# Sparse experts of a vision tower: second feature chunk of two hidden tiles in one 128-row weight load, second layer in rounded halves, gates of all experts beside the identity

## The chip, the cores and the metric

The kernel runs on the eight NeuronCores of one Trainium2 chip. Each core takes 8 of the 64 images and all of the weights; the cores exchange nothing. The metric is the device time of the slowest core, in microseconds (us). Each core has TensorE (PE, matrix products; PEld is its weight load), VectorE (DVE), ScalarE (ACT), GpSimd (POOL) and SyncE (SP, which issues the DMA transfers).

## What is computed

A four-layer tower over 64 images, 38 tokens each of 192 features. The change touches the feed-forward part of layer 2 alone, a mixture of experts with two choices per token and a capacity:

```python
logits = einsum('gsd,de->gse', xg, w_router); probs = softmax(logits)
gate, idx = top_k(probs, 2)
prio = cumsum(one_hot(idx)) * one_hot(idx) - 1          # place in the expert's queue
dispatch = one_hot(prio_se, C)                           # C = 95, 304 tokens a group
combine = dispatch * gate_se[..., None]
expert_in = einsum('gsec,gsd->egcd', dispatch, xg)
h = relu(einsum('egcd,edf->egcf', expert_in, wi))        # 192 -> 768
expert_out = einsum('egcf,efd->egcd', h, wo)             # 768 -> 192
out = einsum('gsec,egcd->gsd', combine, expert_out)
```

## The kernel before

The program is a row of stages, one per layer part; every engine waits for the others at the end of each (`Stages.end`). A core holds 304 tokens, as three tiles of 128, 128 and 48 rows (`TILES`, `ROWS`). The stage of the sparse experts is `SparseExperts` (L1758). Its head routes: DVE builds `sent`, a 0/1 matrix of tokens against the 8 x 95 places, and PE gathers the tokens of all experts with it (L1820) into two PSUM banks per half of the experts; ACT copies them to `x` (L1897). The 192 features are cut into a chunk of 128 rows and one of 64; the second chunk is padded to 128 rows with zeros (L1783).

Then comes a loop over eight experts e. What is ordered is written out by hand, and each engine takes its instructions in the order of its program:

- PE: `turn(0)`, `first(0)`, then for each e `turn(e+1)`, `first(e+1)`, `second(e)`, `combine(e-1)`. `turn` transposes `sent` by a product with the identity (three products, L1833) and fetches the gate of each place (three more, of two columns, L1836). `first` is the first layer: six hidden tiles of 128, each with both feature chunks (L1854, L1855), three tiles in each of two PSUM banks (group g of the expert; banks 0 and 1 are used again by the next expert, which waits for `h1_in`). `second` is the second layer in plain f32 (L1864). `combine` adds the gated result back to the tokens (L1874). A plain f32 product is two instructions in the trace, one of type float32r (a rounded f32) is one.
- ACT: the ReLU of each group from PSUM to `hid` (L1905), and the release of the weight slot to SP after `y1_sum`.
- DVE: `back(e)` sums the gate (L1945) and copies the transposed matrix (L1946, 304 columns); `result(e)` multiplies the second layer's output by the gate and splits it into a rounded part and a rest (L1955, L1956). The order is `back(0)`, then for each e `back(e+1)`, `result(e)`.

The weights of an expert lie in one of five slots and are loaded by SP (L436) as slots come free. `wait(name, k)` waits until event k of that semaphore; `ch.do` issues an instruction and waits for its end.

Of the kernel before, what the change touches and what calls it, by code (L numbers as in the profile page):

```python
# [27 lines left out]
AX_X = mybir.AxisListType.X  # L28

P = 128  # L30
# [32 lines left out]
SLOTS = 5  # L63
# [72 lines left out]
SPARSE_ROUNDED = TILES * (EXPERTS * CAPACITY + 2 * DIM) + P + TILES * EXPERTS * 2 + 2 * TOKENS + 2 * 2 * DIM  # L136
# [25 lines left out]
D_BANK = (4, 2)  # L162

# [3 lines left out]
def build(nc, spec, t_in, out):  # L167
    with ExitStack() as ctx:
# [49 lines left out]
        class Carve:  # L218
# [3 lines left out]
            def __call__(self, rows, *dims):  # L222
# [4 lines left out]
                if len(dims) > 1:  # L227
# [14 lines left out]
                  "norm_in norm_out factor_in factor_spread w_ready q_split q_sum q_in lists_turned lists_in lists_spread squares_spread v_expanded a_in scanned weighed reduced z_ready").split()  # L242
# [1515 lines left out]
        class SparseExperts(Routing):  # L1758
            def __init__(self, acc):
                c = Carve(sparse_mem)  # L1760
                super().__init__(1, acc, c)
                self.rank = c(P, TILES, EXPERTS)
                self.running = c(EXPERTS, 2, TOKENS)
                self.chosen = bank[0:EXPERTS, 4:6, 0:TOKENS]
                exact = Carve(sparse_rounded)
                self.sent, self.x_high, self.x_low = exact(P, TILES, EXPERTS, CAPACITY), exact(P, TILES, DIM), exact(P, TILES, DIM)
                self.ident, self.gate_halves = exact(P, P), exact(P, TILES, EXPERTS, 2)
                self.back = [exact(CAPACITY, TOKENS) for _ in range(2)]
                self.y = [exact(CAPACITY, 2, DIM) for _ in range(2)]
                self.slot_gate = [c(CAPACITY, 1) for _ in range(2)]  # L1770
                self.x = c(P, 2, EXPERTS * CAPACITY)
                self.hid = [c(P, FT, CAPACITY) for _ in range(2)]
                self.n0 = WTE_CH + EXPERTS
                self.half = EXPERTS // 2 * CAPACITY

            def weights(self, e):
                x = slot[(self.n0 + e) % SLOTS]
                return x[:, 0:W1_COLS].rearrange("p (k n) -> p k n", k=2), x[:, W1_COLS:].rearrange("p (f n) -> p f n", f=FT)

            def pool(self, pool, ch):  # L1780

                rows = staged[:, :].rearrange("p (t e) -> p t e", e=DIM)
                ch.step(nc.gpsimd.memset(self.x[:, 1, :], 0.0))  # L1783
# [7 lines left out]
                ch.do(nc.gpsimd.tensor_copy(self.ident.bitcast(F32R), ident))  # L1791

                pool.wait_ge(cnt("d_ready").sem, cnt("d_ready").done(0))
                ch.do(nc.gpsimd.tensor_copy(self.gate_halves[:, :, :, 0].bitcast(F32R), self.gates3))
                nc.gpsimd.tensor_tensor(self.gate_halves[:, :, :, 1].bitcast(F32R), self.gates3, self.gate_halves[:, :, :, 0],
                                        ALU.subtract).then_inc(cnt("dg_ready").sem, 1)

            def pe(self, pe):
# [26 lines left out]
                def turn(e):  # L1825
                    if e == 0:
                        wait("dg_ready", 0)
                    if e >= 2:
                        wait("d_in", e - 2)

                    r32 = lambda x: x.bitcast(F32R)
                    for t in range(TILES):
                        nc.tensor.matmul(bank[0:CAPACITY, D_BANK[e % 2], t * P:t * P + ROWS[t]], r32(self.sent[:, t, e, :]), r32(self.ident[:, 0:ROWS[t]]),  # L1833
                                         start=True, stop=True)
                    for t in range(TILES):
                        last = nc.tensor.matmul(bank[0:CAPACITY, D_BANK[e % 2], TOKENS:TOKENS + 2], r32(self.sent[:, t, e, :]), r32(self.gate_halves[:, t, e, :]),  # L1836
                                                start=(t == 0), stop=(t == TILES - 1))
                    last.then_inc(C["turned_d"].sem, 1)

                def first(e):  # L1840
                    w1 = self.weights(e)[0]
                    pe.wait_ge(*loaded(self.n0 + e))
                    if e == 0:
                        wait("xd_in", 1)
                    if e == EXPERTS // 2:
                        wait("xd_in", 3)
                    slots = slice(e * CAPACITY, (e + 1) * CAPACITY)
                    for g in range(2):
                        n = 2 * e + g
                        if n >= 2:  # L1850
                            wait("h1_in", n - 2)
                        for f in range(3 * g, 3 * g + 3):
                            out_ = bank[:, n % 2, f % 3 * CAPACITY:(f % 3 + 1) * CAPACITY]
                            nc.tensor.matmul(out_, w1[:, 0, f * P:(f + 1) * P], self.x[:, 0, slots], start=True, stop=False)  # L1854
                            last = nc.tensor.matmul(out_, w1[:, 1, f * P:(f + 1) * P], self.x[:, 1, slots], start=False, stop=True)  # L1855
                        last.then_inc(C["h1_sum"].sem, 1)

                def second(e):
                    w2 = self.weights(e)[1]
# [29 lines left out]
            def act(self, act):  # L1889
# [3 lines left out]
                self.exp_act(act, self.lg)  # L1893
                for half in range(2):
                    for k, width in enumerate((KA, KB)):
                        wait("xd_sum", 2 * half + k)
                        nc.scalar.activation(self.x[0:width, k, half * self.half:(half + 1) * self.half], bank[0:width, 6 * half + k, 0:self.half],  # L1897
                                             ACT.Copy).then_inc(C["xd_in"].sem, 1)
                for e in range(EXPERTS):
                    if e >= 2:  # L1900
                        wait("y1_sum", e - 2)
                    for g in range(2):
                        n = 2 * e + g
                        wait("h1_sum", n)
                        nc.scalar.activation(self.hid[e % 2][:, 3 * g:3 * g + 3, :], bank[:, n % 2, 0:3 * CAPACITY].rearrange("p (f n) -> p f n", f=3),  # L1905
                                             ACT.Relu).then_inc(C["h1_in"].sem, 1)
                    if e >= 1:
                        wait("y1_sum", e - 1)
                        act.sem_inc(slot_freed[(self.n0 + e - 1) % SLOTS], 1)
                wait("y1_sum", EXPERTS - 1)  # L1910
                act.sem_inc(slot_freed[(self.n0 + EXPERTS - 1) % SLOTS], 1)

            def dve(self, dve, ch):
# [27 lines left out]
                def back(e):  # L1941
                    wait("turned_d", e)
                    if e >= 2:
                        wait("done_sum", e - 2)
                    ch.step(V.tensor_reduce(self.slot_gate[e % 2], bank[0:CAPACITY, D_BANK[e % 2], TOKENS:TOKENS + 2], AX_X, ALU.add))  # L1945
                    V.tensor_copy(self.back[e % 2].bitcast(F32R), bank[0:CAPACITY, D_BANK[e % 2], 0:TOKENS]).then_inc(C["d_in"].sem, 1)  # L1946

                def result(e):
# [5 lines left out]
                    y, (high, low) = bank[0:CAPACITY, 3, 0:DIM], (self.y[e % 2][:, part] for part in range(2))  # L1954
# [757 lines left out]
def lay_out(i):  # L2712
# [52 lines left out]
    def expert_rows(w1, w2):  # L2765
        w1, w2 = w1.transpose(0, 2, 1), w2.transpose(0, 2, 1)
        rest = np.concatenate([w1[:, KA:], w1[:, KA:]], 1)
        return np.concatenate([w1[:, :KA], rest, w2.reshape(EXPERTS, FT, P, DIM).transpose(0, 2, 1, 3).reshape(EXPERTS, P, -1)], 2)
# [16 lines left out]
                                   expert_rows(swap(a["L2_ffn_wi"]), swap(a["L2_ffn_wo"])),  # L2785
# [18 lines left out]
```

## Time and profile before

| | us |
|---|---|
| runs: lowest / median / highest of 3 | 674.04 / 700.94 / 702.41 |
| the profiled execution, its own time | 669.68 |
| its span on the slowest core (core 4) | 667.9 |
| spans of the eight cores | 664.4 to 667.9 |
| head of the sparse stage (about) | 398 to 417 |
| loop over the sparse experts | 417.07 to 465.6 |

The profile is one execution, read on its slowest core. Busy times of PE are modelled at the ends of matmuls, so what a product costs in a stream is read from the distance between starts. The granted clock is 1.00 at 2.4 GHz and 0.50 at 1.2 GHz.

### The profile page before, as it was taken

What the parts mean: (1) busy time and instruction counts of PE and PEld (TensorE: products, weight loads), DVE (VectorE), ACT (ScalarE), POOL (GpSimd) and SP (SyncE); (2) the same over time, 40 slices, a digit from 0 to 9 for tenths busy, and PEclk for the clock granted to TensorE, in tenths of its full rate; (3) what the DMA queues carried; (4) which work ended last, traced back from release to release, by engine and by line L of the source; (5) the groups of instructions that cost most, each with busy time, mean ns of one, the idle gap of its engine ahead of it and who ended that gap; (6) DMA issues with size and microseconds to landing.
All of it is one profiled execution on the core that took longest, in us unless ns stands there. A gap on an engine that the chain in (4) does not pass through costs nothing.

```text
span 667.9 us, 9337 instructions; the slowest of 8 cores (664.4 to 667.9 us)
## 1 busy us (share of the span) xinstructions
PE 544.1 (81%) x3446; PEld 423.2 (63%) x3471; DVE 453.3 (68%) x840; ACT 302.3 (45%) x607; POOL 115.5 (17%) x144
## 2 busy tenths in 40 slices
PE   5543683947989899998767788998889989989996
PEld 3212383923576799964556545997467745679996
DVE  2369784265757999747599965123688557579985
ACT  1364664253027777447465511111324332577771
POOL 0000000002330000034177722000243205100000
PEclk9757577878999999998977799999979999999999
DMA  8999599999500244510000000377100000004200
GB/s 259 286 342 319 168 300 341 346 338 341 189 1 2 83 166 166 176 73 1 0 1 0 1 0 1 103 248 263 50 2 1 1 1 1 1 1 166 83 1 15
DMA packets 9390, 80.82 MB, mean 121 GB/s; under 512 B 1281, under 2 KB 1826, under 8 KB 2466
## 3 DMA queue, kind: packets, MB, share of 16 engines
q1 hardware_dynamic: 9346, 80.23, 35.7%
q8 instruction: 28, 0.46, 0.3%
q14 instruction: 16, 0.13, 0.1%
HBM read 80.00 MB, written 0.23 MB: 120 GB/s over the span
## 4 chain that ended last, share of the span: by engine, by line
PE 40%; DVE 26%; issue 11%; DMA 10%; POOL 5%; ACT 5%; ACTq 1%; DVEq 1%; SPq 1%; PEldq 0%; POOLq 0%; PEld 0%
DMA slot<-in_wte 10%; PE bank L1616 8%; PE bank L1582 8%; DVE arena L2393 5%; PE bank L301 3%; PE bank L1864 2%; POOL arena L591 2%; DVE wte_parts L484 2%; PE bank L1854 2%; PE bank L690 2%; PE bank L1855 2%; POOL arena L1191 2%; DVE wide L1726 2%; DVE arena L2375 1%; PE bank L366 1%
## 5 line engine op out<-in xcount | busy, mean ns | idle before, releaser
L301 PE MATMUL bank<-resident 128*128 128x512 bf16 (+1 forms) x380 | 100.5, 398 | 28.8 <-POOL rounded L2101 9.3
L301 PEld LDWEIGHTS bank<-resident 128*128 128x128 bf16 x405 | 38.2, 103 | 76.5 <-POOL rounded L2101 14.6
L1616 PE MATMUL bank<-split_mem 128*128 128x304 f32 x480 | 73.6, 302 | 7.7 <-DVE split_mem L1737 3.9
L1582 PE MATMUL bank<-split_mem 128*128 128x304 f32 x480 | 74.9, 304 | 1.0 <-ACT wide L1659 1.0
L1616 PEld LDWEIGHTS bank<-split_mem 128*128 128x128 f32 x480 | 68.4, 188 | 9.1 <-DVE split_mem L1547 4.8
L1582 PEld LDWEIGHTS bank<-split_mem 128*128 128x128 f32 x480 | 69.1, 188 | 1.8 <-ACT wide L1659 1.4
L463 ACT ACTIVATE slot<-slot 128x896 f32<-128x896 f32 x45 | 42.2, 938 | 26.8 <-DMA slot<-in_wte 25.3
L484 DVE TENSOR_REDUCE wte_parts<-slot 128x3 f32<-128x2688 f32 x12 | 35.3, 2948 | 16.9 <-DMA slot<-in_wte 16.7
L1737 DVE TENSOR_TENSOR split_mem<-wide,split_mem 128x608 fp32r<-128x608 f32 x48 | 37.9, 790 | 9.5 <-ACT split_mem L1648 9.0
L2115 POOL TENSOR_TENSOR arena<-arena 128x608 f32<-128x608 f32 x24 | 35.6, 1485 | 16.5 <-DVE arena L2375 11.8
L1726 DVE TENSOR_TENSOR wide<-wide,bank 128x608 f32<-128x608 f32 x48 | 37.4, 779 | 0.0
L2393 DVE TENSOR_TENSOR_SCAN arena<-arena,bank 128x304 f32<-128x304 f32 x48 | 34.7, 765 | 1.7 <-ACT arena L2301 1.7
L1659 ACT ACTIVATE wide<-bank,rest 128x304 f32<-128x304 f32 x48 | 24.0, 512 | 13.3 <-PE bank L1582 11.4
L1659 ACT ACTIVATE wide<-bank,late 128x304 f32<-128x304 f32 x48 | 23.9, 512 | 13.2 <-PE bank L1582 11.4
L325 ACT ACT_TABLE_LOAD x17 | 21.8, 1283 | 16.8 <-DMA resident<-in_resident 10.5
L1648 ACT ACTIVATE split_mem<-wide 128x608 fp32r<-128x608 f32 x32 | 22.6, 707 | 13.0 <-DVE wide L1726 12.7
L1540 DVE TENSOR_TENSOR split_mem<-slot,split_mem 128x1536 fp32r<-128x1536 f32 x16 | 28.0, 1752 | 0.3
L595 POOL MEMSET zT<- 1x304 f32 x2 | 0.7, 346 | 155.0 <-DVEq L2426 149.4
L2301 ACT ACTIVATE arena<-bank 128x296 f32<-128x296 f32 x48 | 17.3, 412 | 15.9 <-PE bank L2205 15.9
L1945 DVE TENSOR_REDUCE sparse_mem<-bank 95x1 f32<-95x2 f32 x8 | 1.2, 155 | 33.9 <-PE bank L1874 27.1
L1389 ACT ACTIVATE arena<-arena 128x608 f32<-128x608 f32 x12 | 8.5, 711 | 34.4 <-DVE arena L1322 34.4
L1525 ACT ACTIVATE split_mem<-slot 128x1536 fp32r<-128x1536 f32 x16 | 23.7, 1482 | 0.9 <-DVEq L2426 0.7
(364 smaller groups left out, 1160.2 us busy)
## 6 DMA issues: line engine op xcount, KB each, us to landing
slot<-in_wte SPq DMA_DIRECT2D x27, 1344.0 KB, 17.0
slot<-in_experts SPq DMA_DIRECT2D x24, 1344.0 KB, 7.0
late<-in_late SPq DMA_DIRECT2D x1, 3360.0 KB, 23.7
late<-in_wo SPq DMA_DIRECT2D x1, 1728.0 KB, 24.9
slot<-in_wte SPq DMA_DIRECT2D x3, 448.0 KB, 17.3
rest<-in_rest SPq DMA_DIRECT2D x1, 1281.0 KB, 18.8
arena<-in_patches SPq DMA_DIRECT2D x1, 912.0 KB
arena<-in_w_emb SPq DMA_DIRECT2D x1, 576.0 KB
```

Of the source, the lines that this page charges most:

```text
L301: nc.tensor.matmul(bank[:, b, first:], constants[:, 0:P], constants[:, first:], start=True, stop=True)
L463: last = nc.scalar.activation(x[:, self.j, :], x[:, self.j, :], ACT.Copy, accum_out=wte_parts[:, self.j, self.c:self.c + 1])
L484: nc.vector.tensor_reduce(wte_parts[:, :, c:c + 1], table_chunk(c), AX_X, ALU.add).then_inc(slot_freed[c % SLOTS], 1)
L1525: nc.scalar.activation(self.w1_high[e % 2].bitcast(F32R), self.raw(e)[0], ACT.Copy).then_inc(cnt("w1_high").sem, 1)
L1540: nc.vector.tensor_tensor(self.w1_low[e % 2].bitcast(F32R), self.raw(e)[0], self.w1_high[e % 2], ALU.subtract).then_inc(low.sem, 1)
L1582: last = nc.tensor.matmul(bank[:, n % 4, 0:TOKENS], r32(w), r32(x), start=(i == 0), stop=(i == len(pairs) - 1))
L1616: last = nc.tensor.matmul(bank[:, y, 0:TOKENS], r32(w2[:, f, own:own + P]), r32(x), start=(e == 0 and f == 0 and i in (0, 3)), stop=(e == ...
L1659: nc.scalar.activation(self.hid[e % 2][:, f, :], bank[:, n % 4, 0:TOKENS], ACT.Gelu, bias=self.b1[:, n:n + 1]).then_inc(self.h_ready.sem, 1)
L1726: product = V.tensor_tensor(self.hid[b][:, part], self.hid[b][:, part], gate, ALU.mult)
L1737: V.tensor_tensor(self.hid_low[b][:, part].bitcast(F32R), self.hid[b][:, part], self.hid_high[b][:, part], ALU.subtract).then_inc(self.hid ...
L2115: nc.gpsimd.tensor_tensor(self.weighed[n % 2].rearrange("p (t n) -> p n t", n=STATE), st, self.qb[:, :, img * SEQ:(img + 1) * SEQ], ALU.mu ...
L2393: last = V.tensor_tensor_scan(self.state[n % STATES][:, half * GT:(half + 1) * GT], self.decay[b][:, half * GT:(half + 1) * GT], bank[:, 2 ...
```

## The change

- `turn`: identity and the gates of all experts (both halves, 16 columns) lie side by side in `turning`, one copy per token tile. Three products of 144 columns replace six. `back` sums the expert's own two columns over three tiles and copies 3 x 128 columns.
- `first`: the 64-row second chunks of two hidden tiles lie above one another in one 128-row weight block (packed on the host). The block meets a moving operand of 2 x 95 columns, `x_pair`, whose two blocks hold the features in the upper or lower 64 rows and zeros elsewhere. Per expert three such products and six of the first chunk replace twelve. Groups are now four and two tiles. ACT fills `x_pair` with two copies per half in place of one; POOL zeroes 1520 columns in place of 760.
- `second`: ACT rounds the weights (`w2_high`, 1152 columns), DVE makes the rest (`w2_low`). ACT's ReLU now writes the rounded hidden values, DVE the rest (`hidden_low`). Per tile PE does one float32r product of 384 columns (high times high and low) and one of 192 (low times high). `result` first adds the two halves of PSUM (a copy and an addition more).
- Waits: `first` of the next expert waits for DVE's `sparse_low` where it waited for ACT's `h1_in`. DVE's order is `w2_low(0)`, `back(0)`, then for each e `hidden_low(e)`, `w2_low(e+1)`, `result(e)`, `back(e+1)`. DVE releases the weight slot, after `hidden_low`.

```diff
-                self.ident, self.gate_halves = exact(P, P), exact(P, TILES, EXPERTS, 2)
-                self.back = [exact(CAPACITY, TOKENS) for _ in range(2)]
+                self.turning = exact(P, TILES, P + 2 * EXPERTS)
+                self.back = [exact(CAPACITY, TPAD) for _ in range(2)]
...
                 def turn(e):
...
                     for t in range(TILES):
-                        nc.tensor.matmul(bank[0:CAPACITY, D_BANK[e % 2], t * P:t * P + ROWS[t]], r32(self.sent[:, t, e, :]), r32(self.ident[:, 0:ROWS[t]]),
-                                         start=True, stop=True)
-                    for t in range(TILES):
-                        last = nc.tensor.matmul(bank[0:CAPACITY, D_BANK[e % 2], TOKENS:TOKENS + 2], r32(self.sent[:, t, e, :]), r32(self.gate_halves[:, t, e, :]),
-                                                start=(t == 0), stop=(t == TILES - 1))
+                        last = nc.tensor.matmul(bank[0:CAPACITY, D_BANK[e % 2], t * n:(t + 1) * n], r32(self.sent[:, t, e, :]), r32(self.turning[:, t, :]),
+                                                start=True, stop=True)
...
                         if n >= 2:
-                            wait("h1_in", n - 2)
-                        for f in range(3 * g, 3 * g + 3):
-                            out_ = bank[:, n % 2, f % 3 * CAPACITY:(f % 3 + 1) * CAPACITY]
-                            nc.tensor.matmul(out_, w1[:, 0, f * P:(f + 1) * P], self.x[:, 0, slots], start=True, stop=False)
-                            last = nc.tensor.matmul(out_, w1[:, 1, f * P:(f + 1) * P], self.x[:, 1, slots], start=False, stop=True)
+                            wait("sparse_low", n - 2)
+                        for pair in SPARSE_PAIRS[g]:
+                            at = pair % 2 * 2 * CAPACITY
+                            nc.tensor.matmul(bank[:, n % 2, at:at + 2 * CAPACITY], rest[:, pair * P:(pair + 1) * P],
+                                             self.x_pair[:, e].rearrange("p a b -> p (a b)"), start=True, stop=False)
+                            for k in range(2):
+                                f = 2 * pair + k
+                                last = nc.tensor.matmul(bank[:, n % 2, at + k * CAPACITY:at + (k + 1) * CAPACITY], w1[:, f * P:(f + 1) * P], self.x[:, slots],
+                                                        start=False, stop=(k == 1))
...
                 def second(e):
-                    wait("h1_in", 2 * e + 1)
+                    wait("sparse_low", 2 * e + 1)
+                    wait("w2s_low", e)
                     if e:
                         wait("y_in", e - 1)
                     for f in range(FT):
-                        last = nc.tensor.matmul(bank[0:CAPACITY, 3, 0:DIM], self.hid[e % 2][:, f, :], w2[:, f, :], start=(f == 0), stop=(f == FT - 1))
+                        nc.tensor.matmul(bank[0:CAPACITY, 3, 0:2 * DIM], r32(self.hid[e % 2][:, f, :]), r32(w2[:, f, :]), start=(f == 0), stop=False)
+                        last = nc.tensor.matmul(bank[0:CAPACITY, 3, DIM:2 * DIM], r32(self.hid_low[e % 2][:, f, :]), r32(w2[:, f, 0:DIM]), start=False, stop=(f == FT - 1))
...
             def act(self, act):
+                w2_high(0)
                 for half in range(2):
...
+                    for k in range(2):
+                        last = nc.scalar.activation(self.x_pair[k * KB:(k + 1) * KB, own, k, :], bank[0:KB, 6 * half + 1, 0:self.half].rearrange("p (e n) -> p e n", n=CAPACITY), ACT.Copy)
+                w2_high(1)
                 for e in range(EXPERTS):
                     if e >= 2:
                         wait("y1_sum", e - 2)
+                        w2_high(e)
...
             def dve(self, dve, ch):
...
+                def w2_low(e):
+                    wait("w2s_high", e)
+                    V.tensor_tensor(self.w2[e % 2][:, :, DIM:].bitcast(F32R), self.weights(e)[2], self.w2[e % 2][:, :, 0:DIM], ALU.subtract).then_inc(C["w2s_low"].sem, 1)
+
+                def hidden_low(e):
+                    for g in range(2):
+                        n, own = 2 * e + g, SPARSE_TILES[g]
+                        wait("h1_in", n)
+                        V.scalar_tensor_tensor(self.hid_low[e % 2][:, own, :].bitcast(F32R), bank[:, n % 2, 0:(own.stop - own.start) * CAPACITY].rearrange("p (f n) -> p f n", n=CAPACITY), 0.0,
+                                               self.hid[e % 2][:, own, :], ALU.max, ALU.subtract).then_inc(C["sparse_low"].sem, 1)
+                    wait("w2s_low", e)
+                    dve.sem_inc(slot_freed[(self.n0 + e) % SLOTS], 1)
...
                 def result(e):
...
+                    ch.do(V.tensor_copy(y, bank[0:CAPACITY, 3, 0:DIM]))
+                    ch.do(V.tensor_tensor(y, y, bank[0:CAPACITY, 3, DIM:2 * DIM], ALU.add))
                     ch.do(V.tensor_scalar(high.bitcast(F32R), y, self.slot_gate[e % 2], None, ALU.mult))
                     V.scalar_tensor_tensor(low.bitcast(F32R), y, self.slot_gate[e % 2], high, ALU.mult, ALU.subtract).then_inc(C["y_in"].sem, 1)
 
+                w2_low(0)
                 back(0)
                 for e in range(EXPERTS):
+                    hidden_low(e)
+                    if e + 1 < EXPERTS:
+                        w2_low(e + 1)
+                    result(e)
                     if e + 1 < EXPERTS:
                         back(e + 1)
-                    result(e)
```

## Rows read from the trace of the kernel before

**Rows 1.** Busy time by stretch, the loop: PE, PEld, DVE, ACT, POOL, granted clock, DMA
```profile
417.00:466.00 49.00, 46.58 (x386) 45.98 (x384) 10.76 (x34) 8.49 (x19) 0.00 (x0) 1.00 0.58 200
```
**Rows 2.** Timeline of PE, one expert of eight: start, length, what [idle before, releaser]
```profile
428.57 2.12 PE L1864 MATMUL bank<-slot,sparse_mem 128*95 128x192 f32 x12
430.39 0.90 PE L1874 MATMUL bank<-sparse_rounded 95*128 95x192 f32 x6
431.13 0.35 PE L1833 MATMUL bank<-sparse_rounded 128*95 128x128 f32 x3
431.32 0.39 PE L1836 MATMUL bank<-sparse_rounded 128*95 128x2 f32 x3
431.58 0.44 PE L1854 MATMUL bank<-sparse_mem,slot 128*128 128x95 f32 x2
...
434.31 2.12 PE L1864 MATMUL bank<-slot,sparse_mem 128*95 128x192 f32 x12
```
**Rows 3.** Timeline of PE, entry and exit of the loop
```profile
415.70 1.53 PE L1820 MATMUL bank<-sparse_rounded 128*128 128x380 f32 x8
417.07 0.35 PE L1833 MATMUL bank<-sparse_rounded 128*95 128x128 f32 x3
...
420.70 0.44 PE L1854 MATMUL bank<-sparse_mem,slot 128*128 128x95 f32 x2
...
461.54 2.16 PE L1864 MATMUL bank<-slot,sparse_mem 128*95 128x192 f32 x12 [1.56 <-DVE sparse_rounded L1956]
...
464.75 0.84 PE L1874 MATMUL bank<-sparse_rounded 95*128 95x192 f32 x6 [0.45 <-DVE sparse_rounded L1956]
```
**Rows 4.** Timeline of DVE, the last experts and the end of the loop
```profile
460.16 0.46 DVE L1946 CAST sparse_rounded<-bank 95x304 fp32r<-95x304 f32 x1
460.54 0.40 DVE L1955 TENSOR_SCALAR sparse_rounded<-bank,sparse_mem 95x192 fp32r<-95x192 f32 x1
460.98 0.41 DVE L1956 SCALAR_TENSOR_TENSOR sparse_rounded<-bank,sparse_mem,sparse_rounded 95x192 fp32r<-95x192 f32 x1
...
465.63 0.87 DVE L1965 TENSOR_TENSOR h<-h,bank 128x192 f32<-128x192 f32 x3 [1.03 <-PE bank L1874]
```
**Rows 5.** Groups of DVE by shape: busy us, mean ns of one, idle before
```profile
L408 DVE COPY h<-bank 128x192 f32<-128x192 f32 x2 | 0.7, 358 | 7.9 <-PE bank L423 7.9
L1965 DVE TENSOR_TENSOR h<-h,bank 128x192 f32<-128x192 f32 x2 | 0.6, 352 | 1.0 <-PE bank L1874 1.0
L286 DVE TENSOR_SCALAR staged<-h,mean_var,rstd 128x192 f32<-128x192 f32 x12 | 4.0, 376 | 0.2
L786 DVE SCALAR_TENSOR_TENSOR arena<-bank,rest 96x304 f32<-96x304 f32 x4 | 2.1, 530 | 3.4 <-PE bank L701 3.1
L1540 DVE TENSOR_TENSOR split_mem<-slot,split_mem 128x1536 fp32r<-128x1536 f32 x16 | 28.0, 1752 | 0.3
```
**Rows 6.** ACT group by shape; timelines of ACT and POOL, head of the stage
```profile
L1533 ACT ACTIVATE split_mem<-slot 128x1152 fp32r<-128x1152 f32 x16 | 18.5, 1157 | 0.0
...
417.27 0.48 ACT L1897 ACTIVATE sparse_mem<-bank 64x380 f32<-64x380 f32 x1 [0.53 <-PE bank L1820]
...
411.87 0.79 POOL L1794 CAST sparse_rounded<-gates 128x24 fp32r<-128x24 f32 x1 [9.14 <-DVE sparse_rounded L1938]
```
**Rows 7.** DMA issues of the page: count, KB each, us to landing
```profile
slot<-in_experts SPq DMA_DIRECT2D x24, 1344.0 KB, 7.0
```
**Rows 8.** Busy time by stretch, as rows 1: layer 2's attention; the loop's end
```profile
350.00:360.00 10.00, 7.22 (x35) 5.86 (x37) 10.00 (x16) 5.26 (x17) 7.65 (x8) 0.76 0.00 0
...
460.00:470.00 10.00, 6.44 (x38) 4.51 (x39) 5.72 (x23) 3.18 (x5) 0.86 (x4) 1.00 0.81 277
```
**Rows 9.** Timeline of PE: layer 2's attention, then products at 1.2 GHz in layer 3
```profile
344.00 0.39 PE L301 MATMUL bank<-resident 128*128 128x512 bf16 x1 [1.75 <-POOL rounded L2101]
...
350.85 0.39 PE L301 MATMUL bank<-resident 128*128 128x512 bf16 x1 [1.89 <-POOL rounded L2101]
...
488.88 2.90 PE L1232 MATMUL bank<-late,arena 96*114 96x192 f32 x8
```

More of the change, by code:

```diff
@@ L1777, in weights @@
                 x = slot[(self.n0 + e) % SLOTS]
-                return x[:, 0:W1_COLS].rearrange("p (k n) -> p k n", k=2), x[:, W1_COLS:].rearrange("p (f n) -> p f n", f=FT)
+                return x[:, 0:HIDDEN], x[:, HIDDEN:HIDDEN + HIDDEN // 2], x[:, W1_COLS:].rearrange("p (f n) -> p f n", f=FT)
             def pool(self, pool, ch):
                 rows = staged[:, :].rearrange("p (t e) -> p t e", e=DIM)
-                ch.step(nc.gpsimd.memset(self.x[:, 1, :], 0.0))
+                ch.step(nc.gpsimd.memset(self.x_pair, 0.0))
                 for t in range(TILES):
@@ L1893, in act, with w2_high @@
                 self.exp_act(act, self.lg)
+                def w2_high(e):
+                    act.wait_ge(*loaded(self.n0 + e))
+                    nc.scalar.activation(self.w2[e % 2][:, :, 0:DIM].bitcast(F32R), self.weights(e)[2], ACT.Copy).then_inc(C["w2s_high"].sem, 1)
+                w2_high(0)
                 for half in range(2):
[L1895 to L1898, printed above, removed]
+                    wait("xd_sum", 2 * half)
+                    nc.scalar.activation(self.x[:, half * self.half:(half + 1) * self.half], bank[:, 6 * half, 0:self.half], ACT.Copy).then_inc(C["xd_in"].sem, 1)
+                    wait("xd_sum", 2 * half + 1)
+                    own = slice(half * EXPERTS // 2, (half + 1) * EXPERTS // 2)
+                    for k in range(2):
+                        last = nc.scalar.activation(self.x_pair[k * KB:(k + 1) * KB, own, k, :], bank[0:KB, 6 * half + 1, 0:self.half].rearrange("p (e n) -> p e n", n=CAPACITY), ACT.Copy)
+                    last.then_inc(C["xd_in"].sem, 1)
+                w2_high(1)
                 for e in range(EXPERTS):
@@ L1901, in act @@
                         wait("y1_sum", e - 2)
+                        w2_high(e)
                     for g in range(2):
-                        n = 2 * e + g
+                        n, own = 2 * e + g, SPARSE_TILES[g]
                         wait("h1_sum", n)
-                        nc.scalar.activation(self.hid[e % 2][:, 3 * g:3 * g + 3, :], bank[:, n % 2, 0:3 * CAPACITY].rearrange("p (f n) -> p f n", f=3),
+                        nc.scalar.activation(self.hid[e % 2][:, own, :].bitcast(F32R), bank[:, n % 2, 0:(own.stop - own.start) * CAPACITY].rearrange("p (f n) -> p f n", n=CAPACITY),
                                              ACT.Relu).then_inc(C["h1_in"].sem, 1)
[L1907 to L1911, printed above, removed]
             def dve(self, dve, ch):
@@ L1944, in back @@
                         wait("done_sum", e - 2)
-                    ch.step(V.tensor_reduce(self.slot_gate[e % 2], bank[0:CAPACITY, D_BANK[e % 2], TOKENS:TOKENS + 2], AX_X, ALU.add))
-                    V.tensor_copy(self.back[e % 2].bitcast(F32R), bank[0:CAPACITY, D_BANK[e % 2], 0:TOKENS]).then_inc(C["d_in"].sem, 1)
+                    turned = bank[0:CAPACITY, D_BANK[e % 2], 0:TILES * (P + 2 * EXPERTS)].rearrange("p (t n) -> p t n", t=TILES)
+                    ch.step(V.tensor_reduce(self.slot_gate[e % 2], turned[:, :, P + 2 * e:P + 2 * e + 2], AX_XY, ALU.add))
+                    V.tensor_copy(self.back[e % 2].bitcast(F32R).rearrange("p (t n) -> p t n", t=TILES), turned[:, :, 0:P]).then_inc(C["d_in"].sem, 1)
+                def w2_low(e):
[3 more added lines that the diff above has]
+                    for g in range(2):
+                        n, own = 2 * e + g, SPARSE_TILES[g]
+                        wait("h1_in", n)
[3 more added lines that the diff above has]
+                    dve.sem_inc(slot_freed[(self.n0 + e) % SLOTS], 1)
                 def result(e):
```

32 lines of the change are left out of this document (20 added, 12 removed).

## The prediction

> **What bounds the stage now.** I first took the table of busy time by stretch, to see which engine fills the loop over the sparse experts: PE is busy 46.58 of 49.00 us at the full clock, DVE 10.76, ACT 8.49 [rows 1]. Next comes PE's timeline over one expert, to see whether anything stops it. From one `second` to the next (428.57 to 434.31) its groups follow one another without idle time: 1.82 us of second layer, 0.74 of `combine`, 0.45 of `turn`, 2.73 of first layer, 5.74 in all [rows 2]. So the loop runs at PE's pace, DVE and ACT wait for it, and PE itself waits only at the end, 1.56 us before the last second layer [rows 3]. The loop begins at 417.07 and its last product ends at about 465.6 [rows 3, 4]. A change of PE's work is worth its full size only as long as PE stays the bound; so the second thing to read is what the new work costs on DVE and where it stands in DVE's order.
>
> **PE's work per expert.** Distances between starts are the prices.
> - `turn`: six products took 0.45; the first three took 0.19 at up to 128 columns, the second three 0.26 at two columns [rows 2]. Three of 144 columns lie between; I take 0.25, a gain of 0.20.
> - `first`: twelve of the 24 instructions stay, at 2.73/24 = 0.114, so 1.37. The six others carry 190 columns; the nearest row is the f32 product of 192 columns, 1.82/12 = 0.152 [rows 2], so 0.91. Sum 2.28, a gain of 0.45.
> - `second`: the wide float32r product is nearest to L1820, 380 columns, eight of which start from 415.70 until `turn` follows at 417.07, 0.17 apart [rows 3]. The narrow one, 192 columns, lies between 0.123 (0.74/6, `combine`, with wider weights) and 0.095 (0.19/3 for 128 columns, scaled) [rows 2]; its 95 weight columns are those of the second row, so I take 0.10. 6 x (0.17 + 0.10) = 1.62, a gain of only 0.20: as the f32 product already streams 192 columns per instruction at 0.152, the rounded halves save little.
> - `combine` stays at 0.74.
>
> PE's sum is 4.89 against 5.74. If PE remained the bound, eight experts would give back 8 x 0.85 = 6.8 us.
>
> **DVE's work per expert.** `result` becomes a copy from PSUM (0.36), an addition (0.35), a scaling (0.38) [rows 5] and the old last step (0.41), each waiting for the one before with a gap of 0.04 [rows 4]: 1.62. `back` copies 384 columns; L1946 took 0.46 for 304 [rows 4], and 80 columns at 1.04 ns (from 352 ns for 192 and 1752 for 1536 [rows 5]) add 0.08; with the small sum ahead, which the copy overlaps, I take 0.62. `hidden_low`: 530 ns for 304 columns [rows 5] gives 0.61 for the group of 380 and 0.41 for that of 190. `w2_low`, 1152 columns: 1752 ns less 384 x 1.04 gives 1.35. In all 4.6 us a step. DVE is not full, so its busy time alone decides nothing. Its order does.
>
> **The new chain.** `first(e+2)` writes the banks that `hidden_low(e+1)` reads, and it now waits for that instruction, where it waited for ACT. On DVE `hidden_low(e+1)` is queued behind `result(e)` and `back(e+1)`, and `result(e)` waits for `second(e)`, though the hidden values of e+1 were finished before `second(e)` began. So PE can't start the next first layer until DVE has gone through all of it:
>
> second 1.62, and 0.16 until its last product is out (0.90 against 0.74 for `combine` [rows 2]); result 1.62; back and the first group of `hidden_low` 0.62 + 0.61, less 0.14 because an instruction that doesn't depend on its forerunner starts 0.07 before that one ends (460.54 against 460.62 [rows 4]); DVE to PE 0.14 (about 461.40 to 461.54 [rows 3, 4]); first 2.28. Sum 6.91 against 5.74, +1.17 an expert. Of this PE idles 2.02; `combine` and `turn` hide in DVE's part, `w2_low` (1.35) under first and second (3.90).
>
> By the Trainium skill (TensorE: Matmul & The Clock Gate, its table of specifications) VectorE takes its instructions as a strict first-in first-out queue, and only TensorE can draw weight loads forward; by that rule `hidden_low` can't pass, and the trace agrees, with L1955 behind L1946 as in the program.
>
> **Entry and exit.** At entry ACT has one copy more and `w2_high(1)` ahead of the first ReLU: 417.27 + 2 x 0.48 + 1.16 [rows 6] = 419.4; ReLU of 380 columns 0.48, `hidden_low` 0.61, crossings: `first(1)` starts near 420.7, where it did before [rows 3]. From there six steps of 6.91 bring `first(7)` to 462.2. Then 2.28 + 1.78 + 1.62 + 1.09 + 0.34 (second group of `hidden_low`) + 0.14 lead to `second(7)` at 469.4, and 1.78 + 1.62 + 0.14 + 0.84 (last `combine` [rows 3]) to the end at 473.8, against 465.6: **+8.2 us**.
>
> **What costs nothing.** POOL's longer zeroing and wider identity copy (about 1.3 us together, if they scale with columns) lie in the 9.14 us in which it waits for DVE [rows 6]; without that cover the gates would come later by this much. `w2_high(0)` lies in ACT's wait ahead of the gather, `w2_low(0)` in DVE's wait for `turn(0)`; uncovered they would cost 1.16 and 1.35 once. The slots are freed about when they were and a load lands in 7.0 us [rows 7], a fifth of the five experts that lie ahead; SP has nothing else behind it. A later `w2_high(e)` waits on ACT for `second(e-2)`; behind it stands only the ReLU of e, some 3 us later.
>
> **The clock.** PE has had no such gaps in this loop. The nearest rows are in layer 2's attention, where PE idles 1.75 and 1.89 us, 6.85 us apart [rows 9], and the granted clock averages 0.76, a mixture of 2.4 and 1.2 GHz, while DVE is full [rows 8]. After one gap of 1.56 us at the end of this loop it stayed 1.00 [rows 3, 8]. At 1.2 GHz eight f32 products of 192 columns took 2.90 us [rows 9], at 2.4 GHz twelve took 2.12 [rows 2]: about double. Ends: no fall, 0; a mean clock of 0.75 as in the attention, 3.90 x (1/0.75 - 1) = 1.3 a step, seven steps, +9.1. The gap of 2.02 is nearer to the gaps that lost the clock. But there DVE keeps the rhythm at 6.85, while here every fall lengthens its own step and shifts the next gap. I take four steps of seven: **+5.2 us**. By the Trainium skill (the same page, Why this matters for your kernels) gaps of such a length between bursts should leave the clock up; the trace of the attention disagrees. By that rule the sum would be +8.2, the second case below.
>
> **Sum.** 669.7 + 8.2 + 5.2 = 683.1, or +2.0%. That is on the level of the profiled execution (669.68, span 667.9). The runs shown lie higher: 674.04, and a median of 700.94, 4.7% above the profile, which nothing in this stage explains. If the changed kernel's runs fall on the median's level, the same +2.0% reads about 715.
>
> **The cases.**
> 1. Chain with some falls of the clock, 679 to 688: 0.60. About half lies over 2%.
> 2. Chain, clock up all through: 677.9 (+1.2%): 0.17. For it: the 1.56 us gap at 1.00.
> 3. Chain with a fall in every step: 687 to 690: 0.14, slower by over 2%. For it: the attention's rows.
> 4. Not slower. DVE's part of the chain (result, back, `hidden_low`, crossings: 3.01 plus 0.16) turns out short. From 2.0 down the step is no longer than the old 5.74; at 1.0 it hides behind `combine` and `turn`, PE is the bound with 4.89, and the time is 669.7 - 6.8 = 663. Against it: four dependent DVE steps of 192 columns have their own rows at 0.35 to 0.42. 0.05.
> 5. The rounded halves don't stream as cheaply as counted. At the f32 price (0.30 and 0.15) `second` takes 2.7, +1.1 on every step, about 692. Against it: L1820 at 0.17. 0.04, slower.
>
> A measurement of this kernel can tell about 2% from no change; that is 13.4 us, right where case 1 lies. Faster by over 2%: 0.02 (more than case 4 gives). Within 2%: 0.17 + 0.30 + 0.03 = 0.50. Slower: 0.30 + 0.14 + 0.04 = 0.48. The likeliest case with its price bounds is 675 to 690. Since the time may be taken on either level, the range goes from 675 to 719; below lies case 4, above most of case 5.
>
> **What would show it.** Right: PE idle before L1854's successor (the pair product of `first`), about 2 us per expert, released by DVE's `hidden_low`; steps of 6.9 us where the clock is 1.00 and up to 1.5 more where it falls; PE busy near 4.9 a step; granted clock under 1.00 in the loop on several cores; no shift before 420.7 or after the stage. Wrong: a step near 4.9 with no idle time (case 4), `second` over 2 us at 1.00 (case 5), ReLU or `w2_low` as releaser.

## The result and the profile after

| | us |
|---|---|
| changed kernel, median of 4 runs (lowest to highest) | 687.03 (685.87 to 689.79) |
| before, beside it, median of 4 runs (lowest to highest) | 687.49 (671.19 to 702.41) |
| ratio, 95% interval | 1.022 (1.0155 to 1.0285) |
| the same kernel later, median of 6 runs | 687.11 |
| its ratio, 95% interval | 1.019 (1.0147 to 1.0233) |
| span of the profiled execution, slowest core (core 7) | 684.7 |
| loop over the sparse experts on that core | 421.90 to 482.45 |

The two medians in the table can't be set against each other: two of the four runs of before were disturbed, so the ratio is taken over 674.04 and 671.19 alone. The changed kernel is slower by about 2%: both intervals lie clear above 1, and both take in 1.02, so whether it is more or less than 2% isn't told.

The table of busy time by stretch (PE, PEld, DVE, ACT, POOL, granted clock, DMA) on the slowest core: the whole loop, which answers to [rows 1], and four parts of it.

```profile
421.90:482.50 60.60, 44.86 (x313) 42.60 (x311) 30.60 (x72) 17.04 (x27) 0.00 (x0) 0.92 0.51 182
...
425.00:430.00 5.00, 4.33 (x33) 4.13 (x33) 2.21 (x5) 1.31 (x3) 0.00 (x0) 1.00 0.75 275
432.00:442.00 10.00, 8.09 (x39) 7.78 (x39) 4.01 (x11) 1.98 (x3) 0.00 (x0) 0.66 0.32 124
442.00:450.00 8.00, 6.61 (x39) 6.40 (x39) 3.48 (x9) 1.99 (x3) 0.00 (x0) 0.79 0.49 174
450.00:457.00 7.00, 4.96 (x39) 4.75 (x39) 4.14 (x11) 1.98 (x3) 0.00 (x0) 1.00 0.56 198
```

It took 48.5 us before, on every core; now it takes 60.6 here and 57.4 to 60.6 on the eight cores. PE is busy for less of it than before (44.86 against 46.58, part of it at the lower clock), and DVE for almost three times as long (30.60 against 10.76). The next rows are PE's timeline on that core: the starts of two early steps, then one step in full where the clock is up. They answer to [rows 2].

```profile
432.19 0.97 PE L1856 MATMUL bank<-sparse_mem,slot 128*128 128x190 f32 x2 [2.49 <-DVE sparse_rounded L1971]
...
442.14 0.89 PE L1856 MATMUL bank<-sparse_mem,slot 128*128 128x190 f32 x2 [1.86 <-DVE sparse_rounded L1971]
...
450.62 0.56 PE L1856 MATMUL bank<-sparse_mem,slot 128*128 128x190 f32 x2 [1.87 <-DVE sparse_rounded L1971]
451.02 0.58 PE L1860 MATMUL bank<-sparse_mem,slot 128*128 128x95 f32 x4
...
452.92 0.39 PE L1871 MATMUL bank<-sparse_rounded 128*95 128x384 f32 x1
453.15 0.25 PE L1872 MATMUL bank<-sparse_rounded 128*95 128x192 f32 x1
...
454.55 0.79 PE L1882 MATMUL bank<-sparse_rounded 95*128 95x192 f32 x6
455.18 0.40 PE L1838 MATMUL bank<-sparse_rounded 128*95 128x144 f32 x3
457.44 0.56 PE L1856 MATMUL bank<-sparse_mem,slot 128*128 128x190 f32 x2 [1.86 <-DVE sparse_rounded L1971]
```

L1856 and L1860 are the first layer (the paired product, the products of the first chunk), L1871 and L1872 the second, L1882 `combine`, L1838 `turn`. The last step is 457.44 - 450.62 = 6.82 us against 5.74. PE's own work in it fell to 2.30 + 1.63 + 0.63 and about 0.24 for `turn`, but ahead of the next step's paired product (457.44) PE is idle for 1.86 us, and what ends that time is L1971, `hidden_low`. DVE's timeline over the same step shows what stands ahead of it:

```profile
454.75 0.35 DVE L1983 COPY sparse_mem<-bank 95x192 f32<-95x192 f32 x1 [2.75 <-PE bank L1872]
455.14 0.35 DVE L1984 TENSOR_TENSOR sparse_mem<-sparse_mem,bank 95x192 f32<-95x192 f32 x1
455.53 0.32 DVE L1985 TENSOR_SCALAR sparse_rounded<-sparse_mem 95x192 fp32r<-95x192 f32 x1
455.88 0.41 DVE L1986 SCALAR_TENSOR_TENSOR sparse_rounded<-sparse_mem,sparse_rounded 95x192 fp32r<-95x192 f32 x1
456.21 0.15 DVE L1960 TENSOR_REDUCE sparse_mem<-bank 95x1 f32<-95x6 f32 x1
456.29 0.54 DVE L1961 CAST sparse_rounded<-bank 95x384 fp32r<-95x384 f32 x1
456.75 0.80 DVE L1971 SCALAR_TENSOR_TENSOR sparse_rounded<-bank,sparse_rounded 128x380 fp32r<-128x380 f32 x2
457.47 1.34 DVE L1965 TENSOR_TENSOR sparse_rounded<-slot,sparse_rounded 128x1152 fp32r<-128x1152 f32 x1
```

DVE idles 2.75 us until the second layer is out (L1872), then goes through the four steps of `result` (L1983 to L1986), the two of `back` (L1960, L1961), and only then `hidden_low` (L1971, both groups in one line). L1965 is `w2_low`. The chain goes round: first layer 2.30, second layer until DVE starts 1.83, `result` to its end 1.54, `back` and the first group of `hidden_low` until PE starts 1.15.

Not every step is that short. From 432.19 to 442.14 a step takes 9.95 us, the next 8.48, the rest 6.82. The granted clock averages 0.66 and 0.79 there, a mixture of 2.4 and 1.2 GHz, and the two instructions of a paired product take 0.97 and 0.89 where they take 0.56 at 2.4 GHz. These are two falls and not one: microsecond by microsecond the granted clock is 0.50 from 432 to 438, 1.00 from 439 to 442, and 0.50 again from 443 to 445. The first fall follows the longest wait, 2.49 us: `first(2)` has no `combine` ahead of it that would shorten it. All eight cores show a step of 8.4 to 9.95 us at this place, and the five slowest loops (60.4 to 60.6) have a second of 8.4 to 8.5. The two loops of 58.7 have their second fall at the end, behind the wait for `second(7)` (2.28 us on core 1), and it costs them 1.3 us.

### The profile page after: what moved, and what is told of

It is laid out like the page before. It is cut to its first block, busy times and chain, and to the rows that moved or that the text cites. A ratio compares the mean times of both kernels' runs of the same rounds, so it can differ in the third digit from the quotient of the medians.

```text
span 684.7 us, 9272 instructions; the slowest of 8 cores (674.4 to 684.7 us)
## 1 busy us (share of the span) xinstructions
PE 545.2 (80%) x3399; PEld 418.0 (61%) x3399; DVE 475.3 (69%) x880; ACT 312.7 (46%) x617; POOL 116.3 (17%) x144
## 4 chain that ended last, share of the span: by engine, by line
PE 42%; DVE 20%; issue 12%; DMA 12%; POOL 6%; ACT 4%; SPq 1%; DVEq 1%; ACTq 0%; POOLq 0%; PEldq 0%; PEld 0%
DMA slot<-in_wte 12%; PE bank L1584 9%; PE bank L1618 9%; PE bank L303 4%; DVE arena L2427 3%; POOL arena L593 2%; POOL arena L1193 2%; DVE wte_parts L486 2%; PE bank L692 2%; PE bank L1856 2%; PE bank L1860 2%; PE bank L1871 1%; DVE arena L2409 1%; PE bank L368 1%; PE bank L669 1%
## 5 line engine op out<-in xcount | busy, mean ns | idle before, releaser
L303 PE MATMUL bank<-resident 128*128 128x512 bf16 (+1 forms) x405 | 108.1, 404 | 29.8 <-POOL rounded L2135 11.5
L1618 PE MATMUL bank<-split_mem 128*128 128x304 f32 x480 | 74.3, 304 | 6.4 <-DVE split_mem L1739 3.8
L1584 PE MATMUL bank<-split_mem 128*128 128x304 f32 x480 | 77.2, 310 | 1.0 <-ACT wide L1661 1.0
L1618 PEld LDWEIGHTS bank<-split_mem 128*128 128x128 f32 x480 | 69.5, 190 | 7.4 <-issue 4.3
L1584 PEld LDWEIGHTS bank<-split_mem 128*128 128x128 f32 x480 | 71.2, 194 | 1.8 <-ACT wide L1661 1.5
L486 DVE TENSOR_REDUCE wte_parts<-slot 128x3 f32<-128x2688 f32 x12 | 35.3, 2952 | 18.7 <-DMA slot<-in_wte 18.5
L1661 ACT ACTIVATE wide<-bank,rest 128x304 f32<-128x304 f32 x48 | 24.3, 514 | 15.5 <-PE bank L1584 13.4
L327 ACT ACT_TABLE_LOAD x17 | 21.8, 1283 | 12.7 <-DMA resident<-in_resident 12.4
L1856 PE MATMUL bank<-sparse_mem,slot 128*128 128x190 f32 x48 | 14.8, 396 | 12.3 <-DVE sparse_rounded L1971 12.3
```

Of the source, the lines that this page charges most:

```text
L303: nc.tensor.matmul(bank[:, b, first:], constants[:, 0:P], constants[:, first:], start=True, stop=True)
L486: nc.vector.tensor_reduce(wte_parts[:, :, c:c + 1], table_chunk(c), AX_X, ALU.add).then_inc(slot_freed[c % SLOTS], 1)
L1584: last = nc.tensor.matmul(bank[:, n % 4, 0:TOKENS], r32(w), r32(x), start=(i == 0), stop=(i == len(pairs) - 1))
L1618: last = nc.tensor.matmul(bank[:, y, 0:TOKENS], r32(w2[:, f, own:own + P]), r32(x), start=(e == 0 and f == 0 and i in (0, 3)), stop=(e == ...
L1661: nc.scalar.activation(self.hid[e % 2][:, f, :], bank[:, n % 4, 0:TOKENS], ACT.Gelu, bias=self.b1[:, n:n + 1]).then_inc(self.h_ready.sem, 1)
L1856: nc.tensor.matmul(bank[:, n % 2, at:at + 2 * CAPACITY], rest[:, pair * P:(pair + 1) * P], self.x_pair[:, e].rearrange("p a b -> p (a b)") ...
```

## Experiments

The theory: VectorE's order puts `hidden_low` behind `result`, so that PE's first and second layers and DVE's work run one after the other, and the wait that arises also costs clock. The rivals: the volume of work on VectorE; the price of the new products; a clock that falls for another reason. The edits shift line numbers: the paired product is also L1859 and L1855 below, `hidden_low` also L1970, L1974 and L1968.

**1. The order on VectorE alone**

```diff
                 back(0)
+                hidden_low(0)
+                w2_low(1)
                 for e in range(EXPERTS):
-                    hidden_low(e)
                     if e + 1 < EXPERTS:
-                        w2_low(e + 1)
+                        hidden_low(e + 1)
                     result(e)
                     if e + 1 < EXPERTS:
                         back(e + 1)
+                    if e + 2 < EXPERTS:
+                        w2_low(e + 2)
```

> The changed kernel with another order on VectorE alone: hidden_low(0) and w2_low(1) ahead of the loop, then for each expert hidden_low(e+1), result(e), back(e+1), w2_low(e+2). No instruction is added or taken away. Theory A (the order on VectorE makes the chain): TensorE no longer waits ahead of the pair product; a step falls from the 6.82 us of the changed kernel to TensorE's own work, about 4.7 (second 1.57, combine 0.62, turn 0.25, first 2.28); the loop takes about 42 us instead of 57.4 to 60.6, against 48.5 before; no fall of the clock in it; time about 0.99 of before. Theory B (VectorE's volume of work is the bound, 4.5 us and its waits): the step stays over 6 us whatever the order. Theory C (the products themselves are dearer than before): step over 5.7 without idle time.

The loop takes 41.6 us on every core, at the full clock. On the slowest core, by stretch and in PE's timeline:

```profile
421.40:463.10 41.70, 38.94 (x314) 37.50 (x312) 30.82 (x72) 17.02 (x27) 0.00 (x0) 1.00 0.74 265
```

```profile
442.53 0.79 PE L1882 MATMUL bank<-sparse_rounded 95*128 95x192 f32 x6
443.16 0.40 PE L1838 MATMUL bank<-sparse_rounded 128*95 128x144 f32 x3
443.39 0.53 PE L1856 MATMUL bank<-sparse_mem,slot 128*128 128x190 f32 x2
...
447.30 0.79 PE L1882 MATMUL bank<-sparse_rounded 95*128 95x192 f32 x6
```

A step is 4.77 us, PE doesn't idle in it, and DVE does the same 31 us of work as in the changed kernel. That is theory A with its numbers: order decides, neither volume nor the products' price. The time is 669.13 us, 0.9946 of before (0.9905 to 0.9987), a smaller gain than the loop's 6.9 us (1.0%); more on this below experiment 8.

**2. The weights' rest made by GpSimd**

```diff
-                w2_low(0)
                 back(0)
                 for e in range(EXPERTS):
                     hidden_low(e)
-                    if e + 1 < EXPERTS:
-                        w2_low(e + 1)
                     result(e)
...
+                for e in range(EXPERTS):
+                    pool.wait_ge(cnt("w2s_high").sem, cnt("w2s_high").done(e))
+                    nc.gpsimd.tensor_tensor(self.w2[e % 2][:, :, DIM:].bitcast(F32R), self.weights(e)[2], self.w2[e % 2][:, :, 0:DIM], ALU.subtract).then_inc(cnt("w2s_low").sem, 1)
```

> The changed kernel with w2_low (1.34 us an expert) made by GpSimd instead of VectorE, all orders kept. Theory A (chain through result, back and hidden_low): w2_low was hidden, so a step at full clock stays near 6.8 us, a little more if GpSimd slows VectorE's reads or is itself late (1152 columns at 2.4 ns are 2.8 us, hidden under 6.8). Theory B (VectorE's volume): the step falls by about 1.3 to 5.5 us.

PE's timeline of two steps and one of GpSimd's instructions (slowest core):

```profile
441.90 0.56 PE L1859 MATMUL bank<-sparse_mem,slot 128*128 128x190 f32 x2 [1.86 <-DVE sparse_rounded L1970]
448.72 0.56 PE L1859 MATMUL bank<-sparse_mem,slot 128*128 128x190 f32 x2 [1.86 <-DVE sparse_rounded L1970]
...
454.09 2.78 POOL L1804 TENSOR_TENSOR sparse_rounded<-slot,sparse_rounded 128x1152 fp32r<-128x1152 f32 x1 [4.04 <-ACT sparse_rounded L1908]
```

VectorE has 1.34 us less to do per step, and the step is still 6.82 us with the same idle 1.86. Volume falls as a cause; `w2_low` was hidden, as counted. The one time taken is 684.02 us.

**3. The wait filled with dummy products**

```diff
                         turn(e + 1)
+                        if e >= 1:
+                            for _ in range(26 if e == 1 else 18):
+                                nc.tensor.matmul(bank[:, D_BANK[(e + 1) % 2], 432:], constants[:, 0:P], constants[:, 432:512], start=True, stop=True)
                         first(e + 1)
```

> The changed kernel with dummy bf16 products of 80 columns behind turn(e+1) from the second expert on (26 in the first gap, 18 in each later one), which fill TensorE's wait for hidden_low; nothing else changes. Theory A (the wait costs twice, once as a longer step and once by the clock that falls in it): granted clock 1.00 all through the loop on every core, all steps near 6.8 us, loop about 55.8 us on every core, 1.6 to 4.8 less than in the changed kernel. Rival (the clock falls for the sake of something else, the denser products or the other cores): falls and steps of 8.4 to 9.9 us stay. If the dummies take over 0.1 us each, steps are longer by what is over the wait.

The first six steps of the slowest core and the rest of its loop, by stretch, then one wait in PE's timeline:

```profile
424.70:473.00 48.30, 40.23 (x399) 38.85 (x399) 26.48 (x59) 16.54 (x26) 0.00 (x0) 1.00 0.53 195
473.00:481.80 8.80, 5.42 (x32) 4.58 (x30) 4.13 (x12) 0.49 (x2) 0.00 (x0) 0.81 0.52 189
```

```profile
448.65 0.56 PE L1856 MATMUL bank<-sparse_mem,slot 128*128 128x190 f32 x2 [1.21 <-DVE sparse_rounded L1974]
```

On all eight cores every step from `first(2)` to `first(7)` is 6.8 us. The wait was 1.54 us ahead of `first(2)` and 1.21 ahead of the later ones. Falls are left only at the end, on six cores, where the wait ahead of `second(7)` wasn't filled. The loop takes 55.8 to 57.1 us (57.4 to 60.6 in the changed kernel's first profile). So the clock falls because PE waits. The dummies were shorter than I thought: 18 of them took 1.86 - 1.21 = 0.65 us, and that was enough. The one time taken, 685.73 us, can't show the gain: the slowest core enters the loop at 424.7, where it entered at 421.9 in the changed kernel's profile.

**4. Only the first wait filled** (as 3, with `e == 1`)

> The changed kernel with 26 dummy products in the first long wait alone (2.49 us, behind turn(2); there is no combine yet to shorten it); the later waits of 1.86 us stay empty. Theory D (the long first wait makes the clock fall, and the shorter ones would not): clock 1.00 in the loop on all cores but for its last step, loop about 56 us. Theory E (any wait of 1.86 us can make it fall): falls move to later steps; some cores still have one or two steps of 8.4 us or more, loop 57 to 60.

Core 6, PE's timeline:

```profile
423.14 0.56 PE L1856 MATMUL bank<-sparse_mem,slot 128*128 128x190 f32 x2 [1.54 <-DVE sparse_rounded L1974]
...
429.95 0.56 PE L1856 MATMUL bank<-sparse_mem,slot 128*128 128x190 f32 x2 [1.86 <-DVE sparse_rounded L1974]
...
438.38 0.56 PE L1856 MATMUL bank<-sparse_mem,slot 128*128 128x190 f32 x2 [1.87 <-DVE sparse_rounded L1974]
```

The first wait is down to 1.54, the step behind it is 6.81 us, and the fall comes one step later: behind a wait of 1.86, in the step of 8.43. Four cores show such a step; of the others three have a fall at the loop's end alone and one has none; loops take 55.8 to 58.7, the one time taken is 684.52 us. Theory E holds: the long first wait is not needed for a fall. Whether it makes the first one likelier isn't shown by one execution: a step of 8.4 us or more stands on 4 of 8 cores here, and on 21 of 24 in the three profiled executions that have the long wait (the changed kernel's two and experiment 2).

**5. Pairs and gates without the rounded halves** (second layer, ReLU, waits and VectorE's order as before)

> Only two parts of the change: the paired second chunk with its groups of four and two tiles, and the gates beside the identity. The second layer stays in plain f32, the ReLU writes f32, VectorE's order and the waits are those of before. Theory A: TensorE stays the bound with about 0.25 + 2.28 + 1.82 + 0.74 = 5.09 us a step against 5.74, loop about 43.5 us against 48.5, time 0.992 to 0.993 of before. Rival (the pairs cost more than counted, or ScalarE's longer ReLU of four tiles is waited for): step 5.4 or more.

The loop by stretch on the slowest core, and PE's timeline over the second half of a step:

```profile
422.00:465.60 43.60, 41.51 (x313) 40.92 (x311) 11.08 (x32) 8.92 (x20) 0.00 (x0) 1.00 0.63 223
```

```profile
446.96 2.12 PE L1869 MATMUL bank<-slot,sparse_mem 128*95 128x192 f32 x12
448.78 0.90 PE L1879 MATMUL bank<-sparse_rounded 95*128 95x192 f32 x6
449.52 0.40 PE L1837 MATMUL bank<-sparse_rounded 128*95 128x144 f32 x3
449.75 0.53 PE L1855 MATMUL bank<-sparse_mem,slot 128*128 128x190 f32 x2
```

PE is the bound without idle time, the step is 5.12 us (5.09 expected), the loop 43.6 on every core. The time is 668.99, 0.9945 of before (0.9912 to 0.9979). These two parts are a gain by themselves, and as large a one as experiment 1 shows with the rounded halves besides (0.9946).

**6. The rounded halves without the pairs**

```diff
-                        for pair in SPARSE_PAIRS[g]:
...
+                        for f in range(SPARSE_TILES[g].start, SPARSE_TILES[g].stop):
+                            nc.tensor.matmul(bank[:, n % 2, at:at + CAPACITY], rest[:, pair * P:(pair + 1) * P], self.x_pair[:, e, f % 2, :], start=True, stop=False)
+                            last = nc.tensor.matmul(bank[:, n % 2, at:at + CAPACITY], w1[:, f * P:(f + 1) * P], self.x[:, slots], start=False, stop=True)
```

> Only the rounded halves of the second layer (with VectorE's order of the changed kernel) and the gates beside the identity; the first layer is back to twelve products of 95 columns, with groups of four and two tiles. Theory A: first (2.73) is in the chain, so a step at full clock is 6.82 + 2.73 - 2.28 = 7.3 us, loop about 59 us plus falls; the halves alone account for the whole loss, and the pairs give 0.45 us a step back even in the chain. Rival (the pairs cause the wait): step 5.7 or less.

At the full clock the step is 7.19 us, near the 7.3 expected. What I did not expect is the clock. On the slowest core every step from `first(2)` to `first(7)` takes about 10.4 us, as each of its waits lets the clock fall again:

```profile
456.18 0.51 PE L1857 MATMUL bank<-sparse_mem,slot 128*128 128x95 f32 x2 [1.86 <-DVE sparse_rounded L1968]
...
466.57 0.67 PE L1857 MATMUL bank<-sparse_mem,slot 128*128 128x95 f32 x2 [1.86 <-DVE sparse_rounded L1968]
```

```profile
424.70:503.50 78.80, 63.51 (x362) 60.51 (x360) 30.70 (x71) 17.03 (x27) 0.00 (x0) 0.72 0.39 140
```

The loop takes 78.8 us there and 60.0 on three other cores; the one time taken was 707.54 us. Why the clock falls on this core in every step, and in the changed kernel twice at most, stays open: the waits are the same 1.86 us. The halves with their order are the whole loss; the pairs give part of it back.

**7. The changed kernel again**

> The changed kernel as it is, for a narrower interval beside the others. Theory A with the clock: the loop takes 55.8 us plus 1.6 to 4.8 on every core (57.4 to 60.6), against 48.5 before, so 12.1 us more on a slowest core that takes the most falls: time 1.013 (no core's falls count) to 1.018 of before; what was measured over that (1.022) lies in the entry of the loop, which differs from execution to execution by several us in every kernel, and is no effect of the change. Rival: the change also slows stages outside the loop; then the time stays at 1.022 or more, with an interval that leaves 1.018 out.

The ratio is 1.019 (1.0147 to 1.0233). Loops take 55.8 (core 6, no fall) to 60.6 us, and 12.1 us more on the slowest core are 1.8% of 674. That lies in the interval, so nothing outside the loop is needed to explain the time; 1.022 lies in it too, so a small effect elsewhere isn't excluded, and one of 0.3 us is there (see the next section).

**8. The order of 1, and two instructions moved into waits at the entry**

```diff
                 w2_high(0)
+                w2_high(1)
                 for half in range(2):
...
-                w2_high(1)
...
                 w2_low(0)
+                w2_low(1)
                 back(0)
                 hidden_low(0)
-                w2_low(1)
```

> The order of e1_hidden_first, and besides that ScalarE's w2_high(1) ahead of the gather's copies and VectorE's w2_low(1) ahead of back(0), both in waits at the entry. Theory A: step 4.77 as there; the stall of 0.5 to 1.0 us ahead of first(1) goes, so the loop takes about 40.7 us against 41.6 there and 48.5 before; time about 0.99 of before. Rival (the stall at the entry is the ReLU's and not w2_high's): loop stays at 41.6.

The wait ahead of `first(1)`, 0.52 us in the changed kernel, is now 0.25. It is still `hidden_low` (L1971) that ends it, which waits for the ReLU:

```profile
423.06 0.56 PE L1856 MATMUL bank<-sparse_mem,slot 128*128 128x190 f32 x2 [0.25 <-DVE sparse_rounded L1971]
```

The loop takes about 41.35 us on every core, against 40.7 expected and 41.6 in experiment 1: mostly the rival. The time is 669.77, 0.9933 of before (0.9907 to 0.9959), the best of all, but its interval overlaps those of 1 and 5.

In 1 and 8 the loop gave 6.9 and 7.2 us, the time 3.6 and 4.5. Averaged over all eight cores of the runs that were set against each other, the span falls by more, 5.4 us (661.3 against 666.7) and 5.5 (662.3 against 667.8), so part of what is missing lies in the slowest core's distance from the others. In both profiles the slowest core takes 204.5 and 204.8 us from the loop to the end where most cores take about 202. In 1 its clock averages 0.65 and 0.84 from 20 to 40 us behind the loop, where core 1, at 202.2, has 1.00 and pays with 0.83 in the first 10. One core of the kernel before shows the same 204.5 with the same clock. Whether the shorter loop makes this likelier or the few executions happened so stays open.

## Why the prediction was wrong

The time (683.1 against 687.03) lies in the range, and the mechanism was the one described: a chain through VectorE's order, and a clock that falls in its wait. What failed is the sum into which it was put, in its base, in the clock's term and in a term put at nothing. And a sum of +2.0% was read as 0.50 for within 2% and 0.48 for slower, where the two ratios, 1.022 and 1.019, lie clear above 1. Step by step:

- **The base of the sum failed.** It is 669.7, the profiled execution, which is one of the fastest of before: the two runs that the result is set against are 671.19 and 674.04, the medians beside the experiments 673.53 and 674.1. Of the 33 executions of before that the experiments' ratios rest on, one alone has a slowest core under the profile's 667.9. The same +13.4 on 674 gives 687.4.
- **"No shift before 420.7" failed.** Most of the shift can't be read from one execution: the loop starts at 411.6 to 417.9 on the eight cores of before, at 411.9 to 421.9 after, and at 411.5 to 421.5 in experiment 1. On the two profiles' slowest cores the stage's first router product starts at 398.90 before and 403.41 after, behind stages whose program is the same; why it differs, and whether the change has a part in it, stays open. But 0.3 us are the change's own: from that product to the loop no core takes less than 18.5 us in the changed kernel and the experiments, and seven of the eight cores of before take 18.2. GpSimd's wider identity copy (L1796), which was to cost nothing, took 0.50 us in place of 0.29, and a small VectorE instruction of the routing beside it lasts until it is done, 0.50 us in place of 0.18. That the copy is the cause is read from these times; no run changes it alone. First the line before, then the lines after:

```profile
403.09 0.18 DVE L1923 TENSOR_TENSOR sparse_mem<-sparse_mem 128x24 f32<-128x24 f32 x1
...
407.58 0.50 POOL L1796 CAST sparse_rounded<-resident 128x384 fp32r<-128x384 f32 x1 [0.17 <-POOL sparse_rounded L1793]
407.62 0.50 DVE L1937 TENSOR_TENSOR sparse_mem<-sparse_mem 128x24 f32<-128x24 f32 x1
```

- **The chain held.** A step of 6.91 was counted, 6.82 measured. Part by part: second layer 1.78 (1.83), `result` 1.62 (1.54), `back`, `hidden_low` and the crossing 1.23 (1.15), first 2.28 (2.30). A loop without a fall is 55.8 us (core 6 of experiment 7) against 48.5: +7.3, where +8.2 was the term. Experiments 1 and 2 show its cause: the order, not the work. By the Trainium skill (TensorE: Matmul & The Clock Gate, its table of specifications) VectorE is a strict queue. The runs agree: in 1 the same instructions in another order take 4.77 us a step.
- **The clock held as a cause, not in its count or its price.** Four falls of 1.3 us were taken, +5.2. Measured are at most two per loop, but dearer, 9.95 - 6.82 = 3.1 and 8.48 - 6.82 = 1.7, so +4.8 on the slowest core. That 5.2 and 4.8 lie close is luck. The reason given, that a fall moves the next wait, isn't shown: in the changed kernel the later steps do keep the clock, but in experiment 6 the falls repeat in every step of some cores. The Trainium skill's sentence on idle gaps (same page, Why this matters for your kernels) would have kept the clock up; waits of 1.86 and 2.49 us lowered it here, and the measurement decides.
- **What was to cost nothing.** `w2_low` did. At the entry `first(1)` starts 3.47 us after the loop's first product (421.90 to 425.37), 3.63 before [rows 3], so it is not later, as counted; but experiment 5, without the rounded halves, needs 2.80, and experiment 8, with `w2_high(1)` out of the way, 3.20. The head's 0.3 us, above, were not counted.
- **The rivals.** PE as the bound (case 4) was a matter of order, not of DVE's prices: with the order of experiment 1 the step is 4.77 against the 4.89 counted. Case 4's own bound is a little off, as its 3.01 already holds the 0.16: the step is back at 5.74 from 1.84 down, not from 2.0. Dearer halves (case 5) did not occur: `second` took 1.63 against 1.62.

So the loop's +13.4 came out as +12.1 on the slowest core, and with the head's 0.3 as 12.4, 1.8% of 674. What the ratios, 1.022 and 1.019, show beyond that is within their intervals and has no cause shown. That the forecast +2.0% lies between them is in part luck.

## What to carry to other kernels

When the accumulators that a next product needs are emptied by an engine that also finishes the previous result, that engine's order belongs in the chain: put the instruction whose input is ready first ahead of the one that waits. A wait that this makes on TensorE was paid twice here, as idle time and as a lower clock after it. And a forecast near the size of what can be told apart needs its base from several executions, not from the one that was profiled.

## What was unexpected

- The same wait in each step can cost nothing beyond itself, or almost half the step's length again, on different cores of the same execution: in experiment 6 core 3 keeps the clock at 1.00 from `first(1)` to `first(5)` (steps of 7.2 us, with one wait of 2.49 us and three of 1.86), where core 7 takes 10.4 in every step from `first(2)` on. Waits of 1.21 us cost nothing beyond themselves on any core of experiment 3.
- Eighteen dummy products of 80 columns in bf16 took only 0.65 us, 36 ns each.
- The rounded halves gave PE little: `second` fell from 1.82 to 1.63, the pairs and gates took `first` and `turn` from 3.18 to about 2.53. The smaller part of the gain needed all the new work on DVE.
